# Routed-expert gates: roots moved from GpSimd to ScalarE with a Newton step on VectorE, and gate rows sent in half rows

### What does this kernel compute?

```python
scores = jax.nn.sigmoid(jnp.einsum('th,eh->te', x, gate_w))
... # group and top-8 choice, topi
wsel = jnp.take_along_axis(scores, topi, axis=1)
wsel = wsel / wsel.sum(-1, keepdims=True) * 2.5
cw = jnp.zeros((T, E), jnp.float32).at[jnp.arange(T)[:, None], topi].add(wsel)
x_lat = x @ fc1_w.T
h = relu2(jnp.einsum('tl,eil->eti', x_lat, w1)) * cw.T[:, :, None]   # relu2 = relu squared
routed = jnp.einsum('eti,eli->tl', h, w2) @ fc2_w.T
shared = relu2(x @ shared_up_w.T) @ shared_down_w.T
x = x + jnp.tanh(g_ffn[3]) * (shared + routed)
```

### Which lines change?

The product that feeds the root becomes the gate itself, g = sigmoid * 2.5 / sum, on VectorE. ScalarE takes its square root r behind the fourth unit of the shared expert, and VectorE works out (r + g / r) / 2, masked by the choice of experts. Each expert's row is sent in two halves of 256 KB into eight slots of half a row (same memory), one semaphore each; a slot is filled again as soon as its unit was read, and the first two transfers of each pair of experts are issued ahead of the wait for the ring of weights.

```diff
-        CW7 = [b_[:, n * TOK:(n + 1) * TOK].rearrange("p (h n) -> p h n", h=2) for b_ in (early, late) for n in range(2)]
-        cw7_base = [cw_landed(FF3 - 4 + n) for n in range(4)]
+        CW7 = [b_[:, n * HALF:(n + 1) * HALF] for b_ in (early, late) for n in range(4)]
+        cw7_land = cw_land + tuple(Fs[l][f"land{n}"] for l in (3, 5) for n in range(2))
+        cw7_base = [cw_landed(FF3 - 4 + n) for n in range(4)] + [16 * C1] * 2 + [16 * C2] * 2
...
-            def gates_in_7(e):
-                if e >= 4:
-                    sp.wait_ge(f7["act"], 2 * (e - 4) + 2)
-                sp.dma_start(CW7[e % 4], gates7_dram[e:e + 1, :].partition_broadcast(P)).then_inc(cw_land[e % 4], 16)
+            def gates_in_7(n):
+                if n >= 8:
+                    sp.wait_ge(f7["act"], n - 7)
+                e, half = n // 2, n % 2
+                sp.dma_start(CW7[n % 8], gates7_dram[e:e + 1, half * HALF:(half + 1) * HALF].partition_broadcast(P)
+                             ).then_inc(cw7_land[n % 8], 16)
...
-            for e in range(4):
-                gates_in_7(e)
+            for n in range(8):
+                gates_in_7(n)
             weights_7(2)
             for j in range(2, E3 // 2):
+                gates_in_7(4 * j)
+                gates_in_7(4 * j + 1)
                 if j + 1 < E3 // 2:
                     weights_7(j + 1)
-                gates_in_7(2 * j)
-                gates_in_7(2 * j + 1)
+                gates_in_7(4 * j + 2)
+                gates_in_7(4 * j + 3)
...
-            pool.wait_ge(f7["lread"], 1)
-            pool.tensor_tensor(lc[:, :], lc[:, :], mhalf[:, 0:1].to_broadcast([P, NT * E3]), ALU.pow).then_inc(f7["root"], 1)
             pool.wait_ge(A[6]["pv_full"], NT)
...
                 nc.scalar.activation(sbuf_h[:, n % 2, :], sbuf_s[:, n % 2, :], ACT.Square).then_inc(f8["h"], 1)
+                if n == 3:
+                    act.wait_ge(f["lread"], 1)
+                    nc.scalar.activation(lb[:, :], sig[:, :], ACT.Sqrt).then_inc(f["root"], 1)
...
-            link(v.tensor_scalar(red[:, :], red[:, :], 1.0 / SCALE3, None, ALU.mult))
-            v.tensor_tensor(view(mk, E3), view(lb, E3), over(red[:, :], E3), ALU.mult).then_inc(f7["lread"], 1)
+            link(v.reciprocal(red[:, :], red[:, :]))
+            link(v.tensor_scalar(red[:, :], red[:, :], SCALE3, None, ALU.mult))
+            v.tensor_tensor(view(sig, E3), view(sig, E3), over(red[:, :], E3), ALU.mult).then_inc(f7["lread"], 1)
             v.wait_ge(f7["root"], 1)
-            v.tensor_tensor(rep[:, :], rep[:, :], mk[:, :], ALU.mult).then_inc(f7["gates"], 1)
+            link(v.reciprocal(mk[:, :], lb[:, :]))
+            link(v.tensor_tensor(mk[:, :], mk[:, :], sig[:, :], ALU.mult))
+            link(v.tensor_tensor(mk[:, :], mk[:, :], lb[:, :], ALU.add))
+            v.scalar_tensor_tensor(out=rep[:, :], in0=mk[:, :], scalar=0.5, in1=rep[:, :], op0=ALU.mult, op1=ALU.mult
+                                   ).then_inc(f7["gates"], 1)
...
-                    v.wait_ge(cw_land[k // 2], i * 16 + (cw7_base[k // 2] + 16))
+                    v.wait_ge(cw7_land[k], i * 16 + (cw7_base[k] + 16))
```

More of the change, by code:

```diff
@@ L199, in flamingo_kernel @@
         lg, la, lb, lc, ld, top8 = (kpair[:, SCR + n * NT * E3:SCR + (n + 1) * NT * E3] for n in range(6))
+        sig = la
         gsc = sb("gsc", [P, NT * G3])
@@ L1884, in _ @@
             f7, f8 = Fs[7], Fs[8]
-            sig, sbv, mk, rep = la, lg, lc, ld
+            sbv, mk, rep = lg, lc, ld
             v.wait_ge(f7["e"], 1)
@@ L1953, in group_7 @@
                     v.scalar_tensor_tensor(out=sbuf_t[:, k % 2, :], in0=ps[:, 4 + k % 4, :], scalar=0.0,
-                                           in1=CW7[k // 2][:, k % 2, :], op0=ALU.max, op1=ALU.mult).then_inc(f7["act"], 1)
+                                           in1=CW7[k], op0=ALU.max, op1=ALU.mult).then_inc(f7["act"], 1)
                     if first and k < 4:
```

### What did one profiled run look like?

One profiled execution on the slowest core, in us unless ns is written; L12 is line 12 of the kernel. 1 busy time (PEld: TensorE's weight loads), 2 busy tenths in 40 slices (PEclk: granted clock), 3 DMA queues, 4 the chain that ended last, 5 costly groups with the idle time before them and its releaser, 6 DMA issues.

```text
span 909.9 us, 14736 instructions
## 1 busy us (share of the span) xinstructions
PE 753.9 (83%) x5352; PEld 584.5 (64%) x5352; DVE 574.3 (63%) x1169; ACT 411.0 (45%) x784; POOL 355.4 (39%) x400
## 2 busy tenths in 40 slices
PE   5888769498889999989999988498838994199997
PEld 4666635366668888778777667287727963077775
DVE  4769432751788886866778647635883460078886
ACT  2443111225345657545554535244355331058885
POOL 5101420342885554724445513434210109912331
PEclk9969669659999999989999979699955588599999
DMA  9500000001435454423333100011000000056663
GB/s 365 183 1 1 1 0 1 1 0 34 139 124 165 149 171 145 145 87 116 117 116 111 47 24 24 24 38 32 1 0 4 4 1 0 5 166 227 220 213 122
DMA packets 29053, 75.65 MB, mean 83 GB/s; under 512 B 3877, under 2 KB 5053, under 8 KB 28477
## 3 DMA queue, kind: packets, MB, share of 16 engines
q1 hardware_dynamic: 28844, 73.74, 24.8%
q0 software_dynamic: 144, 1.05, 0.3%
HBM read 73.49 MB, written 1.28 MB: 82 GB/s over the span
## 4 chain that ended last, share of the span: by engine, by line
PE 43%; DVE 25%; POOL 11%; ACT 8%; issue 8%; DMA 4%; DVEq 0%; SPq 0%; POOLq 0%; ACTq 0%
PE ps L589 39%; POOL kpair L568 5%; DMA early<-gates_rows 3%; DVE mid_t L1953 2%; DVE xn L1447 2%; DVE x L1525 2%; ACT probs_r L1107 2%; POOL ctx L474 2%; DVE st L1528 2%; DVE hid_h L1748 1%; DVE hid_h_r L1629 1%; POOL probs_r L451 1%; DVE mid_t L1742 1%; DVE vpair L1496 1%; DVE early L1802 1%
## 5 line engine op out<-in xcount | busy, mean ns | idle before, releaser
L589 PE MATMUL ps<-qT_r,probs_r 128*128 128x512 f32 x768 | 231.3, 405 | 7.8 <-POOL probs_r L451 5.0
L589 PEld LDWEIGHTS ps<-qT_r,probs_r 128*128 128x128 f32 x768 | 144.2, 192 | 42.1 <-POOL probs_r L451 7.4
L451 POOL TENSOR_TENSOR probs_r<-wring,probs_r 128x512 fp32r<-128x512 f32 x72 | 99.6, 1383 | 45.3 <-ACT probs_r L1107 44.1
L589 PE MATMUL ps<-probs_r 128*128 128x512 f32 x288 | 106.2, 410 | 11.2 <-DVE hid_h_r L1629 10.6
L1107 ACT ACTIVATE probs_r<-wring 128x256 fp32r<-128x256 f32 (+1 forms) x160 | 80.2, 504 | 49.3 <-PE ps L589 41.8
L429 POOL TENSOR_SCALAR ve<-mv 128x1 f32<-128x1 f32 x64 | 15.9, 248 | 202.2 <-DVE mv L1529 198.1
L589 PE MATMUL ps<-xn_r,probs_r 128*128 128x512 f32 x288 | 91.5, 400 | 0.0
L1629 DVE TENSOR_TENSOR hid_h_r<-hid_h,probs_r 128x512 fp32r<-128x512 f32 x72 | 58.4, 811 | 41.8 <-ACT probs_r L1107 41.5
L458 POOL TENSOR_TENSOR probs_r<-wring,probs_r 128x256 fp32r<-128x256 f32 x56 | 48.4, 864 | 84.0 <-ACT probs_r L1107 83.3
L589 PEld LDWEIGHTS ps<-probs_r 128*128 128x128 f32 x288 | 55.5, 193 | 29.5 <-DVE hid_h_r L1629 17.5
L1206 ACT ACTIVATE act_s<-ps 128x512 f32<-128x512 f32 x72 | 43.1, 598 | 60.2 <-PE ps L589 59.6
(11 more groups left out here) (260 smaller groups left out, 1429.5 us busy)
## 6 DMA issues: line engine op xcount, KB each, us to landing
wring<-w_dram SPq DMA_DIRECT2D x56, 384.0 KB, 3.1
wring<-w_dram SPq DMA_DIRECT2D x32, 256.0 KB, 2.6
early<-gates_rows SPq DMA_DIRECT2D x16, 512.0 KB, 4.6
late<-gates_rows SPq DMA_DIRECT2D x16, 512.0 KB, 5.4
kpair<-gates_rows SPq DMA_DIRECT2D x28, 256.0 KB, 3.4
late<-late_dram SPq DMA_DIRECT2D x1, 5243.0 KB, 25.6
kpair<-gates_rows SPq DMA_DIRECT2D x8, 224.0 KB, 3.4
kpair<-gates_rows SPq DMA_DIRECT2D x8, 192.0 KB, 3.3
```

What stands on the lines that cost most here:

```text
L451: pool.tensor_tensor(WL[:, n % 2, 0:W2COLS], wring[:, n % 2, 0:W2COLS], WH[:, n % 2, 0:W2COLS], ALU.subtract).then_inc(Fs[l]["up_lo"], 1)
L589: return pe.matmul(o, lhsT, rhs, start=start, stop=stop, skip_group_check=True)
```

### What were the times without the change?

| what | value |
|---|---|
| time, median of 3 runs | 911.57 us (910.29 to 913.41) |
| the profiled execution's own time | 912.13 us |
| its span | 909.9 us |
| PE (TensorE matmul) busy in the span | 753.9 us (83%) |
| DVE (VectorE) busy | 574.3 us (63%) |
| ACT (ScalarE) busy | 411.0 us (45%) |
| POOL (GpSimd) busy | 355.4 us (39%) |
| L568, the power on POOL, one operation | 41.1 us |
| 32 transfers of a gate row, 512 KB, issue to landing (medians of the two destinations) | 4.6 and 5.4 us |
| PE busy between 760.5 and 792.0 us of the span | 1.05 us |

### Faster or slower?

Change in run time: -4.8%.

The changed kernel took 866.86 us (median of 4, 864.39 to 868.62) against 910.93 us (907.05 to 913.41) before: a ratio of 0.9518, 95% interval 0.9474 to 0.9562. It is faster by about 44 us. The span of the profiled execution fell from 909.9 to 863.7 us, its granted clock rose from 0.874 to 0.893.

A forecast was written before the change was run, and what follows sets the result against it. It took one chain to bound the kernel where changed: routing on VectorE, power on GpSimd, gate transposes on TensorE. 911.6 less 32 (root and clock) less 6 (routed loop) was given as 873.5 us, range 867 to 880.5.

The forecast's parts named there:

- Not 41 but 30.5 us: Transposes of the gates: GpSimd's power holds VectorE 41.3 us but TensorE only 30.5 us, so 30.5 us can be won.
- The new root is ready some 4 us before TensorE asks for it: Routing: root done near 754, gates at about 757.2, some 4 us before TensorE's shared-expert work ends at about 761.5.
- the products which feed the root end as before: Routing, ahead of the root: the products feeding it were to end near 750, unchanged.
- Some 1.5 us from the clock: After TensorE's wait: 11 us at clock 0.78 get some 1.5 us shorter at full clock; gate-row store and loads set a floor.
- 6 of the 8.8 us: Routed loop: 6 us of VectorE's 6.4 plus 2.4 us waits for gate rows go; ScalarE and TensorE are nearly as full.
- Half-row slots ... and the first two transfers no longer stand behind the weights' wait: Routed loop: slots freed one unit at a time and earlier-issued transfers should remove most of VectorE's waits for gate rows.
- The other side: Routed loop: 64 transfers one after another at 3.4 us need 218 us, not 97; kernel near 1000 us; chance of slower 0.02.

### Why was the prediction right, and which terms were mis-sized?

The forecast was 873.5 us with a range of 867 to 880.5; the median of 866.86 us lies at the very lower edge of it, 0.14 us below. (Its sum, 911.6 - 32 - 6, makes 873.6.) It forecast 38 us, the two parts measured alone make 40.0, the whole change 44. The direction and both mechanisms held; the term for the routed loop was too small by 2.3 us, and the two profiled executions differ by 5.4 us ahead of the change, which no term held.

The main cause is the power on GpSimd. One operation of 41.1 us held the gates back, TensorE ran out of shared-expert work and stood for 30.5 us; with the root on ScalarE that wait is gone. With the new root alone and the old transfers the kernel took 877.76 us against 909.63: 31.9 us, nearly three quarters of the gain.

**"Not 41 but 30.5 us."** The prediction counted only TensorE's wait, since the engine had 11 us of other work while GpSimd computed. Right: the stretch from the logits to the transposes shrank by 30.4 us, and by 30.5 with the root alone (56.1 to 25.6). The wait of the engine that sets the pace, not the length of the operation taken away, was the price.

**"The new root is ready some 4 us before TensorE asks for it."** Right: 4.3 us in the trace. That the products which feed the root end as before did not hold: they ended 16.0 us behind the start of the exponential on the logits, where it was 13.9 before. It cost nothing, because ScalarE came to the root only behind its fourth square, 0.27 us later still. Root and table load took 1.7 us against 2 allowed; the load was 1.28 us, and no function behind it on ScalarE loaded a table again ahead of the routed loop. The Trainium skill, "ScalarE: Activation LUTs", section "What ACT_TABLE_LOAD costs", gives 1283 ns for a load and a drain of 1380 ns besides; this trace agrees on the load (1.28 us) and has no gap for the drain: the load begins 0.02 us behind the square ahead of it, and the root 0.01 us behind the load. That the slack is real is shown by a run with three Newton steps more ahead of the gates: of 9.1 us more on VectorE TensorE waited 4.4.

**"Some 1.5 us from the clock", because TensorE no longer comes out of an idle stretch.** Right in kind, 0.8 us too small: the way from the transposes to the first routed unit went from 11.2 to 8.9 us, with the granted clock over the stretch at 1.00 instead of 0.78. The store and the loads of the gate rows, feared as a floor there, ended no wait. The run with three Newton steps more shows the same cost in the other direction: a wait of 4.4 us, then a clock of 0.84, and 10.6 us to the first routed unit.

**"6 of the 8.8 us" of VectorE's waits for gate rows in the routed loop.** This is the mis-sized term. The reason given was that ScalarE and TensorE are nearly as full as VectorE. TensorE does bound the loop now (15.00 us busy of 15.00 in the middle of it), but at 88.4 us against 96.7: 8.3 us won. The room was there to be read: in the loop before, TensorE was busy for 89.5 of the 96.7 us. With the transfers changed alone and the power left on GpSimd the loop took 88.4 us too, and the kernel 901.51 us, 8.1 less than before.

**"Half-row slots ... and the first two transfers no longer stand behind the weights' wait."** The prediction credited both. The second did nearly all of it. With the new root and whole rows put back, 9.1 us of waits and a loop of 96.4 us were left. Whole rows of 512 KB with one row of each pair issued ahead of the wait had no waits for gate rows and a loop of 88.4 us; half rows in the old order kept 7.2 us of waits and a loop of 95.3 us. SyncE issues one list in its order: the rows' slots were free, but their transfers were issued behind a wait for weights that GpSimd had still to read.

**"The other side", 64 transfers one after another, near 1000 us.** It did not come. Its 3.4 us for one transfer is what 256 KB of gate rows took elsewhere in the kernel; here a transfer took 4.5 or 4.8 us from issue to landing (medians of the two destinations), 298 us for 64 in a row, and the loop took 88.4. They overlapped, and VectorE waited for none.

**What no term held.** The changed kernel's trace reached the router's logits 5.4 us earlier than that of the kernel before, though no instruction ahead of them does other work. In the seven traces (before, after and the five variants run) that start came between 730.5 and 735.9 us, later with some kernels that have the new root (735.2, 734.4) and earlier with others (730.5, 732.3, 732.6), and at 735.7 with the transfers alone. So it follows neither part of the change by itself. Scatter between executions could make it: the seven runs of the kernel before that stand beside most experiments go from 905.25 us, at a granted clock of 0.883, to 914.2 us at 0.869, and 3.3 of the 5.4 us are there by 207 us of the span (GpSimd's first subtraction of weights starts at 204.2 instead of 207.5 us). But the three kernels that have both the new root and the half rows are the three earliest (730.5 to 732.6), and the four with one or neither the latest (734.4 to 735.9). One trace each cannot part the two, so the cause stays open. The 5.4 us are most of what lies between the 46.2 us by which the two spans differ and the 40.0 us of the two parts measured alone.

### What carries over to other kernels?

Price the removal of a long operation by the wait of the engine that bounds that stretch, and give the replacement only as much room as that engine's other work leaves: here 41 us of GpSimd were worth 30.5 us of TensorE, and the Newton step of 3 us cost nothing, as 4.3 us were still left behind it. When several streams share one issuing queue, look at what the queue waits for before a late transfer, not at the size of the transfer: moving one issue ahead of a wait brought the loop from 96.4 to 88.4 us, as far as eight finer slots with the new order did, and the finer slots alone brought it to 95.3.

### What did the runs show of the hardware that was not expected?

GpSimd's power cost 161 ns for each of 256 columns (41.14 us), where the plain subtraction on the same engine over 256 columns takes 0.98 us on average (L579 in the changed kernel).

Transfers of half the size landed hardly sooner: 256 KB took 4.5 and 4.8 us from issue to landing in the changed kernel (medians of the two destinations), 512 KB 4.6 and 5.4 us before. Why was not tried.

With GpSimd free, its first subtractions of weights moved into the routing, and some of VectorE's operations became slower under them:

```profile
736.76 3.30 POOL L579 TENSOR_TENSOR probs_r<-wring,probs_r 128x256 fp32r<-128x256 f32 x4 [12.58 <-ACT probs_r L1111]
...
737.61 0.85 DVE L1912 TENSOR_TENSOR kpair<-gsc 128x128 f32<-128x128 f32 x1
738.38 0.28 DVE L1913 TENSOR_TENSOR kpair<-gsc 128x128 f32<-128x128 f32 x1
738.69 0.71 DVE L1914 TENSOR_TENSOR kpair<-kpair,rows 128x128 f32<-128x128 f32 x1
```

Before, with GpSimd idle, the same three operations took 0.29, 0.28 and 0.29 us, so two of the three became slower; in the run with the new root alone they took the same 0.85, 0.28 and 0.71 us. Four operations lost 1.8 us in all here. It did not reach the end of the kernel: the products still ended 0.27 us ahead of the square behind which ScalarE takes the root. The Trainium skill, "SBUF — State Buffer", section "Who interferes with whom", says that a VectorE operation with two inputs in SBUF contends with a GpSimd operation that reads SBUF, and that the one that comes second blocks; these rows agree with the contention, and no run here took it apart further.
